# Second norm scaled from the first norm's variances, context projected early, heads averaged by ScalarE and TensorE, in a filtered cross attention

## The diff under test

The second norm does not measure its own variances any more: ScalarE takes its standard deviations from the variances of the first norm, with another scale and constant, VectorE inverts them ahead of the loop, TensorE spreads them behind the scores of tile 0, ScalarE copies them into the place of xn, and GpSimd multiplies them with the centered x and applies gain and bias. The key and value projections and the split of the keys by heads move into the first norm, between its centering and its reciprocals; the query projections follow the first norm. VectorE's sums, scalings and additions over the heads go: ScalarE sums each head by an accumulating pass over the masked probabilities, VectorE inverts the four sums in its third search round, ScalarE scales each head by its inverse, and TensorE adds the four heads and transposes them in one accumulation against a diagonal that holds 0.25 for kept tokens. GpSimd builds the eight diagonals ahead of its first mask. The negation of the largest scores goes from VectorE to ScalarE.

```diff
@@ -2849,6 +2848,11 @@
         self.k_ready = c.sem("l3x_k_ready")
         self.taps = StateSpaceKernel(c, self.tokens_major[:, :, 2 * D:3 * D])
         self.spectrum = c.part(scratch, 8, 2 * D)
+        self.kept_tokens, self.scaled = c.part(scratch + 1280, NT, P), c.part(scratch + 2304, 2, 4 * L)
+        self.kept_tokens_ready = c.sem("l3x_kept_tokens_ready")
+        self.negated = c.sem("l3x_peaks_negated")
+        self.summed = c.sem("l3x_summed")
+        self.inverted = c.sem("l3x_sums_inverted")
         self.product = c.part(scratch + 3072, 8, 2 * D)
         self.xn = c.part(scratch + 5120, N)
         self.mod = c.part(scratch + 6144, N)
@@ -2858,15 +2862,21 @@
         self.res = c.part(scratch + 10240, N)
         self.taps_spectrum = c.part(scratch + 11264, 8, D)
         self.norm = ln.use(c.x, c.h, (c.x_ready, 2 * index + 2))
-        self.norm_in = ln.use(c.h, self.xn, ln.done(self.norm), gain=c.par(s, "g_in"), bias=c.par(s, "n_in"))
+        self.rstd_in = c.peaks[:, 48:56].rearrange("p (i g) -> p i g", i=2)
+        self.std_in_ready = c.sem("l3x_std_in_ready")
+        self.rstd_in_ready = c.sem("l3x_rstd_in_ready")
+        self.rstd_in_spread = c.sem("l3x_rstd_in_spread")
+        self.rstd_in_taken = c.sem("l3x_rstd_in_taken")
+        self.xn_ready = c.sem("l3x_xn_ready")
+        jobs = [(self.k, c.par(s, "wk", CD), c.ctx_t[0:CD, :], None, 32 ** -0.5)]
+        for b in range(B):
+            jobs.append((self.v[0:L, b, :], c.ctx_t[0:CD, b * L:(b + 1) * L], c.par(s, "wv", CD), None, 1.0))
+        self.context = Projections(c, jobs)
         jobs = []
         for i in range(2):
             jobs.append((self.q[:, 512 * i:512 * i + 512], c.par(s, "wq"), c.h[:, 512 * i:512 * i + 512], None,
                          1.0))
-        jobs.append((self.k, c.par(s, "wk", CD), c.ctx_t[0:CD, :], None, 32 ** -0.5))
-        for b in range(B):
-            jobs.append((self.v[0:L, b, :], c.ctx_t[0:CD, b * L:(b + 1) * L], c.par(s, "wv", CD), None, 1.0))
-        self.proj = Projections(c, jobs, norm=ln.done(self.norm_in))
+        self.proj = Projections(c, jobs, follows=True, norm=ln.done(self.norm), early=1)
         self.film_ready = c.sem("l3x_film_ready")
         self.film_taken = c.sem("l3x_film_taken")
         self.scores_ready = c.sem("l3x_scores_ready")
@@ -2905,6 +2915,31 @@
             sp.dma_start(c.dft[:, i, :], dft[i]).then_inc(self.dft_loaded, 16)
         self.taps.sync(sp)
+    def take_context(self, dve):
+        self.context.vector(dve)
+        dve.wait_ge(*self.context.done())
+        split_heads(self.c, self.k, self.k_heads, self.k_ready, "wide_heads")
+    def spread_second_norm(self, pe):
+        c = self.c
+        pe.wait_ge(self.rstd_in_ready, 1)
+        for i in range(2):
+            for g in range(TT):
+                last = c.mm(c.bank[2 + i][:, g * P:(g + 1) * P], self.rstd_in[:, i, g:g + 1].broadcast_to([P, P]),
+                            c.const("ident"))
+            last.then_inc(self.rstd_in_spread, 1)
+    def second_norm(self, pool):
+        c, v = self.c, self.c.nc.gpsimd
+        for i in range(2):
+            cut = slice(i * S, (i + 1) * S)
+            pool.wait_ge(self.rstd_in_taken, i + 1)
+            self.taps.pool_then(pool, v.tensor_tensor(self.xn[:, cut], self.ln.centered[:, cut], self.xn[:, cut],
+                                                      ALU.mult))
+            v.tensor_scalar(self.xn[:, cut], self.xn[:, cut], c.par("l3x", "g_in"), c.par("l3x", "n_in"), ALU.mult,
+                            ALU.add).then_inc(self.xn_ready, 1)
     def film(self, pe, name, first):
         c = self.c
@@ -2915,10 +2950,10 @@
     def tensor(self, pe):
         c = self.c
-        self.ln.tensor(pe, self.norm)
-        self.ln.tensor(pe, self.norm_in)
+        self.ln.tensor(pe, self.norm, self.context.tensor)
         self.proj.tensor(pe)
         pe.wait_ge(self.k_ready, 4)
+        pe.wait_ge(*self.proj.done())
         for t in range(NT):
             b, bank = t // TT, c.bank[t % 2]
             if t >= 2:
@@ -2927,8 +2962,12 @@
                  self.k_heads[:, :, b * L:(b + 1) * L], stop=False)
             c.mm(bank[:, 0:4 * L], c.ones_bf[:], c.key_mask[:, b, :], start=False).then_inc(self.scores_ready, 1)
+            if t == 0:
+                self.spread_second_norm(pe)
             if 1 <= t <= 4:
                 self.taps.tensor(pe, t - 1)
+            if t >= 2:
+                self.turn_average(pe, t - 2)
         pe.wait_ge(self.taps.moved_ready, 4)
         pe.wait_ge(self.taps.taps_placed, 64)
@@ -2941,12 +2980,9 @@
             if m % 4 == 3:
                 last.then_inc(self.taps_transformed, 1)
         for i in range(2):
-            for j in range(TT):
-                t = i * TT + j
-                pe.wait_ge(self.attn_ready, t + 1)
-                last = c.nc.tensor.transpose(c.bank[2 + i][0:L, j * P:(j + 1) * P], self.attn[:, t, :],
-                                             c.const("ident"))
-            last.then_inc(self.attn_turned, 1)
+            if i == 1:
+                self.turn_average(pe, NT - 2)
+                self.turn_average(pe, NT - 1)
             pe.wait_ge(self.attn_t_ready, i + 1)
             c.mm(c.bank[i][:, :], self.v[0:L, i, :], self.attn_t[0:L, i * S:(i + 1) * S]).then_inc(self.ct_ready, 1)
         pe.wait_ge(self.ct_taken, 2)
@@ -2995,22 +3031,33 @@
     def scalar(self, act):
         c = self.c
         self.ln.scalar(act, self.norm)
-        self.ln.scalar(act, self.norm_in)
+        for i in range(2):
+            c.nc.scalar.activation(self.rstd_in[:, i, :], c.bank[2 + i][:, 0:4], ACT.Sqrt, bias=c.const("eps_squared"),
+                                   scale=1.0 + EPS).then_inc(self.std_in_ready, 1)
         for t in range(NT):
             act.wait_ge(self.scores_ready, t + 1)
             if t >= 2:
                 act.wait_ge(self.masked, t - 1)
             c.nc.scalar.copy(self.work[:, t % 2, :], c.bank[t % 2][:, 0:4 * L]).then_inc(self.work_ready, 1)
             act.wait_ge(self.peak_ready, t + 1)
-            if t >= 2:
-                act.wait_ge(self.attn_ready, t - 1)
+            top = c.totals[:, 32 * (t % 2):32 * (t % 2) + 32].rearrange("p (h k) -> p h k", h=4)[:, :, 0]
+            c.nc.scalar.activation(c.peaks[:, 4 * (t % 2):4 * (t % 2) + 4], top, ACT.Identity,
+                                   scale=-1.0).then_inc(self.negated, 1)
+            act.wait_ge(self.negated, t + 1)
             for h in range(4):
                 cut = slice(h * L, (h + 1) * L)
                 last = c.nc.scalar.activation(c.probs[:, t % 2, cut], c.bank[t % 2][:, cut], ACT.Exp,
                                               bias=c.peaks[:, 4 * (t % 2) + h:4 * (t % 2) + h + 1], scale=1.0)
             last.then_inc(self.exp_ready, 1)
+            if t == 0:
+                for i in range(2):
+                    act.wait_ge(self.rstd_in_spread, i + 1)
+                    c.nc.scalar.copy(self.xn[:, i * S:(i + 1) * S], c.bank[2 + i][:, :]).then_inc(self.rstd_in_taken, 1)
             if 2 <= t <= 5:
                 self.taps.scalar_take(act, t - 2)
+            if t:
+                self.scale_by_sums(act, t - 1)
+        self.scale_by_sums(act, NT - 1)
         for i in range(2):
             act.wait_ge(self.taps_transformed, i + 1)
             c.nc.scalar.copy(self.taps_spectrum[:, 4 * i:4 * i + 4, :],
@@ -3024,10 +3071,41 @@
                                    bias=c.par("l3x", "b1")[:, k % 4:k % 4 + 1], scale=1.0).then_inc(self.bent_ready, 1)
         self.ln.scalar(act, self.norm_out)
+    def turn_average(self, pe, t):
+        c, b, j = self.c, t // TT, t % TT
+        pe.wait_ge(self.attn_ready, t + 1)
+        if t == 0:
+            pe.wait_ge(self.kept_tokens_ready, NT)
+        if t == 0:
+            pe.wait_ge(self.rstd_in_taken, 2)
+        for h in range(4):
+            last = c.mm(c.bank[2 + b][0:L, j * P:(j + 1) * P], self.scaled[:, t % 2, h * L:(h + 1) * L],
+                        self.kept_tokens[:, t, :], start=(h == 0), stop=(h == 3))
+        last.then_inc(self.attn_turned, 1)
+    def scale_by_sums(self, act, t):
+        c = self.c
+        probs, sums = c.probs[:, t % 2, :], c.peaks[:, 40 + 4 * (t % 2):44 + 4 * (t % 2)]
+        act.wait_ge(self.masked, t + 1)
+        for h in range(4):
+            cut = slice(h * L, (h + 1) * L)
+            last = c.nc.scalar.activation(probs[:, cut], probs[:, cut], ACT.Identity, accum_out=sums[:, h:h + 1])
+        last.then_inc(self.summed, 1)
+        act.wait_ge(self.inverted, t + 1)
+        if t >= 2:
+            act.wait_ge(self.attn_turned, t - 1)
+        for h in range(4):
+            cut = slice(h * L, (h + 1) * L)
+            last = c.nc.scalar.activation(self.scaled[:, t % 2, cut], probs[:, cut], ACT.Identity,
+                                          scale=sums[:, h:h + 1])
+        last.then_inc(self.attn_ready, 1)
     def search(self, dve, t):
         c, v = self.c, self.c.nc.vector
```

(61 more changed lines are left out.)

## The program it belongs to

```python
# called with x_text = _layernorm(x), x_vision = ctx_768; H, DH, K_TOP = 4, 32, 32
Q = (x_text @ Wq).reshape(Bb, Tt, H, DH)
K = (x_vision @ Wk).reshape(Bb, Gg, H, DH)
scores = jnp.einsum('bthd,bghd->bhtg', Q, K) / np.sqrt(DH).astype(np.float32)
scores = jnp.where(vision_mask[:, None, None, :], scores, -jnp.inf)
topv, topi = jax.lax.top_k(scores, K_TOP)
probs = jax.nn.softmax(topv, axis=-1)
attn = jnp.zeros_like(scores).at[bi, hi, ti, topi].set(probs)
attn_mean = attn.mean(axis=1)
V = x_vision @ Wv
c_t = jnp.einsum('btg,bgd->btd', attn_mean, V)
c_t = c_t * text_mask[..., None]
x = layernorm(x_text, g_norm_in, b_norm_in)
scale_in, shift_in = jnp.split(c_t @ W_film_in + b_film_in, 2, axis=-1)
x = x * (1.0 + mod_gate * scale_in) + mod_gate * shift_in
y = s4d(x, log_dt, A_re, A_im, C_re, C_im, D_skip)      # long convolution, by transforms
...
```

## Where the time went without the edit

| what | value |
|---|---|
| time, median of 3 | 1411.78 us |
| time of the profiled execution | 1412.35 us |
| span in the profile | 1410.6 us |
| TensorE, VectorE, ScalarE, GpSimd busy, whole span | 1291.8, 733.7, 501.4, 249.0 us |
| 1092.0 to 1120.8 us, ahead of the loop: TensorE, VectorE busy of 28.80 | 23.08, 12.91 us |
| 1120.8 to 1186.0 us, the loop: VectorE, TensorE, ScalarE, GpSimd busy of 65.20 | 60.99, 39.01, 16.28, 14.58 us |
| 1186.0 to 1199.2 us, averages to context: TensorE, VectorE busy of 13.20 | 8.89, 5.22 us |
| granted TensorE clock in these three stretches | 0.82, 0.55, 0.50 |
| the four exponentials of one tile, ScalarE | 0.97 us |
| the third and the fourth search start at | 1135.01 and 1143.18 us |

### Its profile

The page is one execution under the profiler, slowest core; times in us unless marked ns, Lnnn a source line. Parts: engine busy times, 40 slices in busy tenths (PEclk is TensorE's granted clock), DMA queues, the critical chain, the costliest instruction groups (busy, mean ns, idle before and its releaser), DMA issues.

```text
span 1410.6 us, 18777 instructions
## 1 busy us (share of the span) xinstructions
PE 1291.8 (92%) x6888; PEld 713.9 (51%) x6908; DVE 733.7 (52%) x2008; ACT 501.4 (36%) x1114; POOL 249.0 (18%) x324
## 2 busy tenths in 40 slices
PE   7999999969999999999899899999999855889999
PEld 4664444447635444466465535445554543545443
DVE  4744333334556333775775545434765597435433
ACT  2454222323255222264264145233455221024233
POOL 0115000140104000000000103898244021000000
PEclk9999999969899999999999689999899755989999
DMA  7000100100000101000000000100300001000110
GB/s 275 2 1 17 51 22 23 48 1 3 2 0 1 48 32 37 8 2 2 0 2 1 1 1 1 45 30 1 120 1 1 1 2 52 1 0 1 32 43 15
DMA packets 8265, 32.64 MB, mean 23 GB/s; under 512 B 1296, under 2 KB 2416, under 8 KB 7536
## 3 DMA queue, kind: packets, MB, share of 16 engines
q1 hardware_dynamic: 8176, 31.46, 6.2%
HBM read 30.67 MB, written 0.52 MB: 22 GB/s over the span
## 4 chain that ended last, share of the span: by engine, by line
PE 83%; issue 7%; DVE 7%; ACT 2%; POOL 1%; DMA 0%; POOLq 0%; SPq 0%; DVEq 0%; ACTq 0%
PE bank L212 76%; PE bank L548 3%; DVE arena L1157 1%; PE bank L1710 1%; PE bank L575 1%; POOL arena L3066 1%; PE bank L731 0%; POOL probs L3070 0%; DMA early_params<-in_params_l0a 0%; PE bank L1020 0%; DVE arena L1855 0%; PE bank L2046 0%; DVE arena L324 0%; ACT hidden L2164 0%; PE bank L1742 0%
## 5 line engine op out<-in xcount | busy, mean ns | idle before, releaser
L2623 DVE TENSOR_TENSOR arena<-arena,bank 128x512 f32<-128x512 f32 (+1 forms) x240 | 160.5, 686 | 286.5 <-PE bank L212 168.0
L212 PE MATMUL bank<-arena 128*32 128x16 f32 (+14 forms) x1972 | 251.8, 415 | 48.8 <-ACT probs L3009 14.1
L212 PE MATMUL bank<-h,expert_weights 128*128 128x512 f32 (+1 forms) x536 | 261.9, 593 | 0.0
L212 PE MATMUL bank<-arena,expert_weights 128*128 128x512 f32 (+1 forms) x480 | 237.8, 592 | 0.8
L212 PEld LDWEIGHTS bank<-arena 32*128 32x128 f32 (+5 forms) x1972 | 145.1, 191 | 114.8 <-issue 28.2
L212 PEld LDWEIGHTS bank<-h,expert_weights 128*128 128x128 f32 (+1 forms) x536 | 99.9, 188 | 123.9 <-issue 119.4
L212 PEld LDWEIGHTS bank<-arena,expert_weights 128*128 128x128 f32 (+1 forms) x480 | 91.0, 190 | 109.3 <-issue 95.2
L2512 ACT ACTIVATE arena<-bank 128x512 f32<-128x512 f32 (+1 forms) x112 | 66.8, 597 | 198.1 <-PE bank L212 198.1
L212 PE MATMUL bank<-scaled_h,expert_weights 128*128 128x512 f32 x168 | 85.8, 592 | 0.0
L2512 ACT ACTIVATE arena<-bank,params_l3f 128x512 f32<-128x512 f32 x64 | 43.4, 687 | 69.0 <-PE bank L212 68.9
L2512 ACT ACTIVATE arena<-bank,params_l2f 128x512 f32<-128x512 f32 x64 | 43.5, 687 | 66.1 <-PE bank L212 66.0
(11 more groups left out here) (339 smaller groups left out, 1834.5 us busy)
## 6 DMA issues: line engine op xcount, KB each, us to landing
expert_weights<-in_l0f_experts SPq DMA_DIRECT2D x8, 768.0 KB, 4.3
expert_weights<-in_l1f_experts SPq DMA_DIRECT2D x8, 544.0 KB, 3.6
expert_weights<-in_l2f_experts SPq DMA_DIRECT2D x8, 512.0 KB, 3.5
early_params<-in_dft SPq DMA_DIRECT2D x2, 2048.0 KB, 10.3
expert_weights<-in_l3f_experts SPq DMA_DIRECT2D x8, 512.0 KB, 3.5
early_params<-in_params_l2a SPq DMA_DIRECT2D x1, 2061.5 KB, 10.9
params_l3x<-in_params_l3x SPq DMA_DIRECT2D x1, 1288.5 KB, 13.5
early_params<-in_params_l0x SPq DMA_DIRECT2D x1, 1024.5 KB, 7.8
```

The lines of the kernel that those rows point to most:

```text
L212: return self.nc.tensor.matmul(out, lhsT, rhs, start=start, stop=stop, skip_group_check=True)
L2623: v.tensor_tensor(self.slot(k), self.slot(k), other, ALU.mult).then_inc(self.hidden_ready, 1)
```

## Timing with the edit

New time over old: 0.9844, so faster.

The changed kernel takes 1391.28 us (median of 4 runs, 1385.99 to 1396.64), the kernel before, run beside it, 1411.63 us (median of 4). The two medians lie 20.4 us apart; the ratio on record is 0.9844, with a 95% interval of 0.981 to 0.9878, or 17 to 27 us. Predicted were 11 us, with 1394 us as the lower end of the range. The profiled execution of the changed kernel took 1396.64 us, the slowest of the four.

What follows compares the result with a forecast made beforehand. The prediction took an unslack chain of waits through the filtered cross attention stage as the bound, with VectorE pacing its loop. Start 8 plus loop 6 minus tail 3 gave 11 us faster: 1400.8 us, range 1394 to 1407.

Steps and rivals of the forecast that it cites:

- The start: Ahead of the loop: query projections follow h directly, context work delays h about 2 us; search starts 8 us earlier.
- The loop: Eight token tiles: VectorE needs about 5.9 instead of 8.1 us a tile; loop shrinks from 63 to about 57, 6 gained.
- the debits: In the loop, against VectorE's saving: ScalarE at 6.0 to 6.4 us a tile, and one GpSimd stall of 6 to 7.
- The stall of the second search: In the loop: GpSimd's norm and kept-token work, some 10 us before its first mask, stalls the search 6 to 7 once.
- the forecast's way to no gain: In the loop: ScalarE's passes do not overlap, tile stays 8.1 us, stall and tail paid, about 1415 us; slower 0.03.
- Behind the loop: After the searches: taps transform queues behind late averages, sixteen head matmuls stand around the context matmuls; 3 us lost.

Runs made afterwards that it cites:

- averaging part alone: Kernel before with only the new head averaging (ScalarE sums, TensorE average, GpSimd diagonals), both norms and projections as before; ratio 0.9919, 1402.41 us.
- norm and context part alone: Changed kernel with search, average and transposes of the kernel before; measured twice against the kernel before: 0.9993 (1413.52 us) and 1.0009 (1415.87 us).

## Looking back

### Why the prediction was wrong in size

**The main cause.** The change made the kernel 20.4 us faster by the medians (1411.63 to 1391.28 us; ratio 0.9844, 0.981 to 0.9878) by taking work out of the one chain that sets the end of this stage. The largest share, 10.9 us, is the loop over the eight token tiles: 62.8 us before, 51.9 after, because the average over the heads and the negation left VectorE, and a tile takes 5.9 instead of 8.1 us. With the averaging part alone the loop was 47.9 us, with the norm and context part alone 63.2. The second share, 7.1 us, is the earlier start of the first search; with the norm and context part alone it was 9.5 and 6.9 us in two profiles. The rest, 3.5 us, lies behind the loop, from the last search to the first modulation: the context matmuls (averages times values) and the film matmuls (scale and shift of the modulation) ran at a higher granted clock. The direction was predicted, the size was not: 11 us were forecast. Of the shortfall the stretch behind the loop makes up 6.5 us (3 us lost were forecast) and the loop 4.9 (6 us gained were forecast); the start fell 0.9 us short of its 8.

**The start: nearly the size, by two errors that cancel, which is luck.** Forecast were 8 us: the query projections follow the first norm directly, and the context work inside that norm delays its output h by about 2 us. Measured were 7.1. h was complete 10.6 us after the start of the residual add that opens the stage, where it had been 6.6 before. With the norm and context part alone, in a profile at a granted clock of 1.0 from 1.3 us behind that start, h came at 8.4, so the context work itself cost the forecast 2 us (1.8). The other 2.2 us go with the clock, for which the forecast had no term: in the changed kernel TensorE was granted 0.5 to 0.6 in the first 4 us and 0.5 again around the spreading of the reciprocals, where the kernel before had 0.8 and 1.0. From h to the first search it took 3.8 us instead of the 5.9 forecast. The first query projection starts on the first half of h, 0.9 us before h is complete, and the projections took 2.35 us, the last three of their four passes at 1.0, instead of the 3.78 that they took at 0.5 in the kernel before.

**The loop: VectorE right, the debits too large.** That VectorE would need about 5.9 us a tile was right. Two debits against it were not. (A third, which no term had, is small: TensorE made one search wait 1.2 us for its scores.)

- The stall of the second search behind GpSimd was forecast at 6 to 7 us and measured at 4.0. The mechanism held: with the masks put ahead of the second norm on GpSimd, the second search lasted 5.9 us instead of 9.95, and the loop 48.9 instead of 51.9. The price of the instructions was wrong. It was carried over by columns from the compare of the masks (0.98 us for 308 columns), and gave some 10 us for the queue; the arithmetic instructions took 0.78 us for 512 columns with one input, 1.31 with two, and 0.35 a piece for the diagonals, 7.1 us together. A compare was no price for a multiplication, though both carry the same name in the profile. The Trainium skill, "GPSIMD Engine Reference", section 3.1, has 769 ns measured for 512 elements in a tight loop without data-dependent branching, its best case; the trace agrees, at 776 ns for one input.
- ScalarE was forecast to need 6.0 to 6.4 us a tile, since a pass (0.24 us) and its accumulator read (0.19) were added. The read overlaps its own pass and the next: four passes with their reads took 1.1 us, one every 0.25, and the tile stayed at VectorE's 5.9. So the forecast's way to no gain, passes that do not overlap and a tile of 8.1 us, did not come about.

**Behind the loop: wrong sign.** Forecast were 3 us lost behind the loop, since the transform of the taps would queue behind late averages and the head sums stand around the context matmuls. Measured were 1.7 us gained up to the second context copy and 1.8 in the film matmuls. The step that failed is the clock of this stretch, for which the forecast had no term. The transform did move: it ended 4.6 us after the last search, where it had ended 7.3 us ahead of that. But with it went the idle gap of 11.9 us that TensorE had ahead of its first context matmul, and a stretch that stood at a granted clock of 0.5 stood at 1.0, so that a context matmul took 1.1 us instead of 2.1. That the work just ahead sets this was shown on the kernel before: with 48 useless matmuls in that gap, nothing of the work behind the loop changed, the context matmuls took 1.1 us each and the time from last search to second context copy went from 11.5 to 9.3 us; with 32, which ended 4.7 us too early, it was 11.1. The Trainium skill, "TensorE: Matmul & The Clock Gate", Part 1, says that the gate goes by how busy the array has been recently and puts an idle one at 1.2 GHz. The kernel before agrees, granted 0.5 (1.2 GHz) at the end of its gap, and so does the run with 48, at 1.0 (2.4 GHz); with 32 the clock outlived the idle 4.7 us and fell only 0.5 us into the next matmul.

For the film matmuls the cause is not shown in this way. They took 2.17 us at 1.0 in the changed kernel and 2.15 at 1.0 with the averaging part alone, against 3.95 at 0.5 before; but in the run with 48 useless matmuls the clock fell to 0.5 just ahead of them, and they took 3.65. Another piece of the gain behind the loop is that ScalarE's passes and scalings let the first copy of the averages start 3.3 us after the last search, where VectorE's average needed 4.2. One of the forecast debits was real: VectorE's second copy of the averages waited 1.06 us for head sums, where it had waited 0.16 for the transposes, 0.9 us of the forecast 3.

**What stays open.** The two parts nearly add up in the stage, but not in the times. From the residual add to the first modulation the averaging part alone gained 18.9 us and the norm and context part alone 9.2 and 7.0; together they gained 21.4. Of the 4.5 to 6.7 us that are missing, 4 are GpSimd's stall, which only arises with both. But the norm and context part alone left the time as it was (0.9993 and 1.0009 of the kernel before, 10 runs each), and the averaging part alone gave 0.9919, some 11 us. In the two profiles of the norm and context part the stages behind took 219.7 and 213.3 us instead of 211.4, in unchanged code and at a granted clock of 0.91 and 0.94 there, against 0.95. The changed kernel's profile had 211.7, at 0.94. Whether an earlier start makes the slower course of the stages behind (219 instead of 211 us) likelier, or chance does, these runs do not settle. The code ahead of the stage varies as much: the residual add that opens it came at 1097.4 to 1105.9 us in eight profiles.

### What to carry to other kernels

Work that leaves the engine whose row of busy time fills the loop is gained until the next engine sets the pace: with the averaging alone 14.9 us of the loop, where VectorE has 2.2 us less to do in each of seven tiles, 15.4 in all. Price what takes its place from rows of the same operation and kind of operand, and see in a timeline whether such rows overlap, before adding their durations. An engine that is off the chain has a queue too: what is put ahead of its first link to the chain is a stall once (4.0 us here), and another order removes it (3.0 us of the loop here, as 1.0 came back as waits for TensorE). Before pricing the matmuls behind a wait, ask what TensorE does just ahead of them after the change, since the same matmul cost 1.1 or 2.1 us by it. And judge a change of 10 us by its stage in the trace as well as by its times, when the same code behind it varies by 8.

### What the runs showed of the hardware

- An accumulator read of ScalarE (0.19 us by its row) added nothing where another pass followed: four passes over 77 columns with reads began 0.25 us apart, and four scalings without reads as well.
- On GpSimd a compare of 308 columns took 0.98 us, while a multiplication and addition over 512 columns took 0.78.
- The granted clock fell 2.0 us into TensorE's idle gap in the kernel before; with 32 useless matmuls in that gap it stayed at 1.0 for the 4.7 us of idle time behind them and fell 0.5 us into the next matmul.
- The same unchanged code behind the first modulation took 211.4, 211.7, 212.1, 211.7 us in four profiles, 213.3 in one, and 219.3 to 219.7 in three. Two profiles of one kernel had 84 matmuls at a granted clock of 0.73 and 96 at 0.91 in the same 20 us. The Trainium skill, "TensorE: Matmul & The Clock Gate", Part 1, calls the number of matmuls at the low clock run-variable; these two profiles agree.
